# A two-layer cross-attention block on eight cores: no warm-up products on TensorE beyond the first query product

## The chip, the cores and the metric

The kernel runs on the 8 NeuronCores of one Trainium2 chip. Each core takes two of the 16 batch items ("lanes" 0 and 1) and shares nothing with the others while it runs. The time is the device time in microseconds of the slowest core. Each core shows in the profile a granted clock of TensorE (PE): 1.0 in a stretch is 2.4 GHz, 0.5 is 1.2 GHz.

## What is computed

The reference, cut to its steps (E = 256 features, 16 heads of 16, S = 256 tokens, FF = 1024):

```
# layer 0: x attends to ctx, one 16x16 weight for all heads, mask along the keys
q, k, v = heads(x) @ wq, heads(ctx) @ wk, heads(ctx) @ wv
a = softmax(where(mask == 0, -1e20, q k^T) / sqrt(E)) v
x = layernorm(a @ w_out + b_out + x)
x = layernorm(relu(x @ w_ff1 + b_ff1) @ w_ff2 + b_ff2 + x)
# layer 1: self-attention with a 256x256 mask, cross-attention to ctx, feed-forward
h = layernorm(x);  x = x + attention(h, h, h, mask1) @ sa_wo + sa_bo
h = layernorm(x);  x = x + attention(h, ctx, ctx) @ ca_wo + ca_bo
h = layernorm(x);  return x + relu(h @ ff_w1 + ff_b1) @ ff_w2 + ff_b2
```

So each lane passes three attentions (numbered 0, 1, 2 in the kernel) and two feed-forward parts.

## The kernel before

**Steps and their order.** The work is cut into some hundred named steps, each with a kind, an attention number and a lane: `("max", 1, 0, hs, j, t)` is one score product of attention 1, lane 0. `merge` (line 338 on) plans them on a model of the engines, with costs from `COSTS`, and yields for every engine a fixed list of steps (`BY["tensor"]`, `BY["vector"]` and so on) and planned start times. Each engine walks its list in that order; semaphores hold a step until its operands are there. TensorE never changes the order of its list, so a step that waits holds all behind it.

**An attention of one lane.** The queries and keys are put by DMA into stacked tiles (`q_stack`, `k_stack`). A first pass of 16 score products (`max`, L1214, 128x512 outputs) goes to VectorE, which takes the row maxima (L1078). In two halves the negated maxima (`ng`, L1092 to L1098) are turned by PE (`nm`, L1331), copied by ScalarE (L966) and sent by a DMA of SyncE (L786) into rows of `q_stack`. A second pass of 16 score products (`exp`, L1219) then has the maximum taken off in the product itself; ScalarE takes the exponential (L992) and PE multiplies by the values (`pv`, L1381). VectorE divides and turns the result back (L1104 to L1118). In attention 1 each score product is preceded by a bias product (L1205) for the mask. There are five PSUM banks for scores and two for all other products (`dense_ps`).

**Around it.** A layer norm is VectorE statistics (L1132, L1134, L1141), a power on GpSimd (L883) and a scaling on VectorE (L1162); PE turns the result (`th`, L1297), ScalarE applies gain and shift (L972) and VectorE splits it in a high and a low part (`tc` L1062, `tl` L1065). Projections and the first feed-forward product are split products (L1173); the second feed-forward product is L1360, the output projection L1341. Lanes 0 and 1 are interleaved in the lists.

**Warm-up products.** `warm_in` is a 128x128 tile of zeros (bf16, set at L998). A warm-up product (`warm_up`, L1223 to L1227) multiplies it by itself, repeated to 512 columns, into a PSUM bank that no step holds; nobody reads the result and no semaphore counts it. They are issued at three places:

- `WARM_FIRST` = 7 at the start, before the constants are there (L1242);
- `WARM_NEXT` = 4 after the first small product, before the first query weight is ready (L1247);
- in the loop over `BY["tensor"]`, ahead of a step, as many as `WARMERS[step]` says (L1252 to L1256). `spare_bank` picks the bank, that of the next dense or score step whose earlier user is planned to be done; if it has an earlier user, PE first waits for it (`bank_left`), which the step itself would do later.

`warmers` (L493 on) fills `WARMERS` from the planned times. It keeps a running lack of PE work and gives each step as many products as the lack holds, at most `WARM_MOST`:

```
    for start, end, _, x in taken:
        lack = max(0.0, lack + WARM_SHARE * (start - now))
        count[x] = min(WARM_MOST, int(lack / WARM_US))
        ...
                    spare = spare_bank(step) if WARMERS[step] else None
                    if spare:
                        if spare in BEFORE:
                            bank_left(BEFORE[spare])
                        warm_up(WARMERS[step], score_ps[:, BANK[spare]] if is_score(spare) else product(spare))
```

The counts that come out: 12 ahead of the first score product of attention 0 (lane 0), 16 ahead of that of attention 1, five each in a few gaps behind a set of maxima, one to four elsewhere.

Of the kernel before, what the change touches and what calls it, by code (L numbers as in the profile page):

```python
# [69 lines left out]
PIECES = {"ff1": FF // PIECE, "qkv": 3 * FT * E // PIECE}  # L70
SPLIT_OF = {n: f"qkv{n[1]}" for n in QKV}

WARM_US, WARM_SHARE, WARM_MOST, WARM_FIRST, WARM_NEXT = 0.22, 0.55, 40, 7, 4
SIZES = {"dense": 2, "score": 5, "probs": 2, "turn": 1}


# [1394 lines left out]
```

## Time and profile before

| | |
|---|---|
| runs | 241.4, 243.75 and 256.14 us; median 243.75 us |
| the profiled execution | 242.8 us |
| its span on the slowest core (core 6) | 241.2 us |
| spans of the eight cores | 235.3 to 241.2 us |
| PE busy on core 6 | 216.8 us (90%) |
| VectorE (DVE) busy | 149.9 us (62%) |
| ScalarE (ACT) busy | 88.5 us (37%) |

The span runs from the first to the last instruction of a core; the execution's own time is 1.6 us longer than the longest span. Busy PE counts the warm-up products like any others, and counts a product as busy until its modelled end, so it says little on how much of the array's time is used. The clock of a stretch stands in the views as `PEclk`.

### The profile page before, as it was taken

To read this page: it belongs to the slowest core of one execution; us is meant where nothing else is said; L and a number is where in the kernel's file an instruction comes from. 1 tells how busy PE (TensorE), PEld (TensorE's weight loads), DVE (VectorE), ACT (ScalarE), POOL (GpSimd) and SP (SyncE) were. 2 spreads that over 40 slices of the span, in tenths; PEclk is the share of its full clock that TensorE was granted. 3 is DMA by queue.
4 is the path that set the end of the run, shared out by engine and by line. 5 is a ranking of instruction groups with operands and counts; after the bars stand their busy time and mean duration, and the time that the engine had idled before them with its cause. 6 is when DMAs were issued, how large, how long until landed. Compare 5 with 4: busy or idle time off the path is not lost.

```text
span 241.2 us, 3959 instructions; the slowest of 8 cores (235.3 to 241.2 us)
## 1 busy us (share of the span) xinstructions
PE 216.8 (90%) x1441; PEld 152.9 (63%) x1441; DVE 149.9 (62%) x325; ACT 88.5 (37%) x182; POOL 85.2 (35%) x140
## 2 busy tenths in 40 slices
PE   8549999788899889697999999998999999999995
PEld 3225556455788778247775677774576566688974
DVE  6429989656632734795846877477956977652001
ACT  5421636356150512012464064511286066341320
POOL 6354065859587755878010003103100003030000
PEclk9989999999999999997999999999999999999999
DMA  6794169430540164440561000332103000000001
GB/s 113 218 285 137 65 120 254 142 118 8 161 146 0 51 147 123 157 154 7 163 251 32 3 3 3 125 143 88 48 5 132 3 3 3 0 3 22 22 3 43
DMA packets 9362, 21.12 MB, mean 88 GB/s; under 512 B 1716, under 2 KB 2660, under 8 KB 9088
## 3 DMA queue, kind: packets, MB, share of 16 engines
q0 software_dynamic: 2896, 10.75, 16.0%
q1 hardware_dynamic: 4400, 6.70, 8.9%
q10 hardware_dynamic: 2048, 3.43, 4.3%
q8 instruction: 12, 0.20, 0.3%
q14 instruction: 6, 0.05, 0.1%
HBM read 10.45 MB, written 0.52 MB: 46 GB/s over the span
## 4 chain that ended last, share of the span: by engine, by line
PE 44%; DVE 18%; issue 16%; DMA 11%; ACT 5%; POOL 4%; SPq 1%; ACTq 0%; DVEq 0%; POOLq 0%
PE dense_ps L1173 12%; PE dense_ps L1360 11%; DVE m_tok L1078 10%; PE pv_ps L1381 6%; DMA q_stack<-nmT 4%; PE score_ps L1219 4%; DMA q_stack<-qT 4%; PE score_ps L1205 4%; PE dense_ps L1341 2%; PE score_ps L1214 2%; DMA probs<-in_ctxT 2%; ACT probs L992 2%; DVE hx L1162 2%; POOL rstd L883 2%; SPq L754 1%
## 5 line engine op out<-in xcount | busy, mean ns | idle before, releaser
L1078 DVE TENSOR_REDUCE m_tok<-score_ps 128x2 f32<-128x512 f32 x96 | 58.7, 683 | 11.3 <-PE score_ps L1214 11.0
L992 ACT ACTIVATE probs<-score_ps 128x512 f32<-128x512 f32 x96 | 49.2, 607 | 36.6 <-PE score_ps L1219 36.6
L1214 PE MATMUL score_ps<-k_stack,q_stack 128*128 128x512 f32 x96 | 40.9, 514 | 5.0 <-DMA q_stack<-qT 4.2
L1219 PE MATMUL score_ps<-q_stack,k_stack 128*128 128x256 f32 x192 | 37.6, 327 | 2.1 <-DMA q_stack<-nmT 1.8
L883 POOL TENSOR_TENSOR rstd<-vare,minus_half 128x2 f32<-128x2 f32 x10 | 7.6, 758 | 81.9 <-DVE vare L1141 81.9
L1219 PEld LDWEIGHTS score_ps<-q_stack,k_stack 128*128 128x128 f32 x192 | 29.6, 191 | 7.4 <-DMA q_stack<-nmT 2.3
L1226 PE MATMUL dense_ps<-warm_in 128*128 128x512 bf16 x109 | 32.6, 406 | 1.8 <-DVE warm_in L998 1.0
L1125 DVE TENSOR_TENSOR y<-dense_ps,res 128x256 f32<-128x256 f32 x20 | 8.5, 425 | 35.6 <-PE dense_ps L1360 24.1
L1360 PE MATMUL dense_ps<-ff_w,hid 128*128 128x256 f32 x128 | 28.7, 381 | 0.6 <-ACT hid L980 0.6
L1214 PEld LDWEIGHTS score_ps<-k_stack,q_stack 128*128 128x128 f32 x96 | 18.6, 202 | 13.6 <-issue 6.6
L1360 PEld LDWEIGHTS dense_ps<-ff_w,hid 128*128 128x128 f32 x128 | 23.9, 190 | 4.9 <-ACT hid L980 1.0
L980 ACT ACTIVATE hid<-dense_ps,col 128x256 f32<-128x256 f32 x32 | 13.4, 471 | 35.2 <-PE dense_ps L1173 35.2
L1173 PE MATMUL dense_ps<-hT,ff_w 128*128 128x256 f32 x192 | 25.0, 286 | 0.9 <-DVE hT L1062 0.6
L1173 PEld LDWEIGHTS dense_ps<-hT,ff_w 128*128 128x128 f32 x192 | 23.6, 188 | 2.5 <-issue 1.5
L1381 PE MATMUL pv_ps<-probs,v_ones 128*32 128x256 f32 x384 | 24.2, 383 | 0.0
L1226 PEld LDWEIGHTS dense_ps<-warm_in 128*128 128x128 bf16 x109 | 9.8, 102 | 14.1 <-issue 6.0
L1381 PEld LDWEIGHTS pv_ps<-probs,v_ones 128*32 128x32 f32 x384 | 10.7, 109 | 9.5 <-issue 2.8
L1205 PE MATMUL score_ps<-bias_qk,ident_bf 128*128 128x512 bf16 x32 | 12.4, 389 | 2.3 <-DMA q_stack<-qT 2.3
L972 ACT ACTIVATE turned<-dense_ps,gain 128x256 f32<-128x256 f32 x16 | 8.2, 568 | 16.7 <-PE dense_ps L1297 9.0
L1341 PE MATMUL dense_ps<-o_w,attn 128*128 128x256 f32 x48 | 12.1, 391 | 2.2 <-DVE attn L1118 1.9
L1162 DVE TENSOR_SCALAR hx<-y,mv,rstd 128x256 f32<-128x256 f32 x16 | 9.5, 637 | 5.2 <-POOL rstd L883 5.2
L833 POOL TENSOR_TENSOR ff_w<-ff_w 128x256 fp32r<-128x256 f32 x16 | 12.0, 752 | 1.3
(99 smaller groups left out, 259.7 us busy)
## 6 DMA issues: line engine op xcount, KB each, us to landing
q_stack<-qT ACTq DMA_DIRECT2D x12, 256.0 KB, 2.5
ff_w<-in_ff POOLq DMA_DIRECT2D x4, 512.0 KB, 7.4
ff_w<-in_ff POOLq DMA_DIRECT2D x2, 1024.0 KB, 7.6
k_stack<-kT SPq DMA_DIRECT2D x16, 128.0 KB, 2.3
q_stack<-qT SPq DMA_DIRECT2D x6, 256.0 KB, 2.9
ff_w<-in_qkv POOLq DMA_DIRECT2D x2, 768.0 KB, 6.3
k_stack<-ctxT SPq DMA_DIRECT2D x8, 128.0 KB, 4.2
row<-in_rows POOLq DMA_DIRECT2D x2, 512.0 KB, 5.9
```

The costliest lines, as they stand in the source:

```text
L980: last = nc.scalar.activation(hid[:, m], d[:, f], ACT.Relu, bias=col[:, c:c + 1])
L992: nc.scalar.activation(probs[:, use % 2, 2 * kt + k::4], score_ps[:, BANK[step]], ACT.Exp, scale=HD ** -0.5).then_inc(probs_ready.sem, 1)
L1078: nc.vector.tensor_reduce(m_tok[:, s, hs, t, j::HSLOTS], score_ps[:, BANK[step]], AX.X, ALU.max).then_inc(max_taken.sem, 1)
L1162: nc.vector.tensor_scalar(hx[:, s, t], y[:, s, t], mv[:, s, t, 0:1], rstd[:, s, t:t + 1], ALU.subtract, ALU.mult).then_inc(ln_done.sem, 1)
L1173: mm = nc.tensor.matmul(ps, w(a, k), mov(b, k), start=(n == 0 and k == 0), stop=(n == 2 and k == FT - 1))
L1205: nc.tensor.matmul(bank_, ident_bf[:], bias.to_broadcast([P, 2, S]), start=True, stop=False)
L1214: return nc.tensor.matmul(bank_, q_stack[:, s, slot, P * t:P * t + P], k_stack[:, s, :, slot], start=(l != 1), stop=True)
L1219: mm = nc.tensor.matmul(bank_[:, h], k_stack[:, s, h, slot, P * kt:P * kt + P], q_stack[:, s, slot], start=(l != 1), stop=(l != 1 or h == 1))
L1226: nc.tensor.matmul(into.rearrange("p a (b q) -> p (a b) q", q=P), warm_in[:, 0], warm_in[:].to_broadcast([P, 4, P]), start=True, stop=True)
L1341: mm = nc.tensor.matmul(d[:, 0], attn[:, s, f, P * t:P * t + P], o_w[:, l, f], start=(f == 0), stop=(f == FT - 1))
L1360: mm = nc.tensor.matmul(d[:, 0], hid[:, k, P * t:P * t + P], ff2_w[:, l, k], start=(k == 0), stop=(k == NF - 1))
L1381: mm = nc.tensor.matmul(pv_ps[32 * j:32 * j + 32, turn % SIZES["turn"], g % 2], v_ones[:, s, kt, SLOTS * h + 2 * g + k, :], probs[:, PROBS ...
```

## The change

One constant: at most 0 warm-up products ahead of a step, in place of at most 40.

```
-WARM_US, WARM_SHARE, WARM_MOST, WARM_FIRST, WARM_NEXT = 0.22, 0.55, 40, 7, 4
+WARM_US, WARM_SHARE, WARM_MOST, WARM_FIRST, WARM_NEXT = 0.22, 0.55, 0, 7, 4
```

`WARMERS[step]` is then 0 for every step, so the branch on `spare` is never entered: no `bank_left` of a spare bank, no warm-up product in the loop. The 7 and 4 products ahead of the loop stay. Nothing else is touched: the plan of the steps does not know of warm-up products, so every list keeps its order.

## Rows read from the trace of the kernel before

**Rows 1.** Spans and mean granted clocks of four of the cores.

```profile
core 1: 235.3 us, clock 0.984
core 2: 235.5 us, clock 1.000
...
core 5: 236.2 us, clock 0.999
core 6: 241.2 us, clock 0.986
```

**Rows 2.** The chain that ended last, by engine, from the page (core 6).

```profile
PE 44%; DVE 18%; issue 16%; DMA 11%; ACT 5%; POOL 4%; SPq 1%; ACTq 0%; DVEq 0%; POOLq 0%
```

**Rows 3.** The warm-up products' line, core 6: count, ns min/median/max, first and last start.

```profile
L1226 PE MATMUL dense_ps<-warm_in x109: 379/379/634, 1.0 to 230.4; 128*128 128x512 bf16 x109
L1226 PE MATMUL score_ps<-warm_in x9: 379/379/389, 24.9 to 170.8; 128*128 128x512 bf16 x9
```

**Rows 4.** Timeline of PE, core 6: start, us, product, count [idle before <-what ended it].

```profile
83.04 0.60 PE L1226 MATMUL dense_ps<-warm_in 128*128 128x512 bf16 x2
85.29 0.63 PE L1297 MATMUL dense_ps<-consts,hx 128*128 128x128 f32 x4 [1.65 <-DVE hx L1162]
85.76 3.62 PE L1360 MATMUL dense_ps<-ff_w,hid 128*128 128x256 f32 x16
...
95.54 3.63 PE L1226 MATMUL dense_ps<-warm_in 128*128 128x512 bf16 x16
101.50 0.38 PE L1205 MATMUL score_ps<-bias_qk,ident_bf 128*128 128x512 bf16 x1 [2.33 <-DMA q_stack<-qT]
...
107.09 1.25 PE L1226 MATMUL dense_ps<-warm_in 128*128 128x512 bf16 x5
110.34 0.38 PE L1331 MATMUL dense_ps<-consts,nm_tok 128*16 128x128 f32 x2 [2.00 <-DVE nm_tok L1098]
```

**Rows 5.** Core 6, then core 5: windows of the same 24 products plus first bias product.

```profile
110.48:114.93 4.45, 4.45 (x27) 4.41 (x25) 1.51 (x3) 1.22 (x3) 3.80 (x8) 0.62 0.04 14
...
106.41:109.34 2.93, 2.93 (x26) 2.88 (x24) 1.52 (x3) 1.21 (x3) 2.69 (x6) 1.00 0.04 11
```

**Rows 6.** Core 1, then core 2: first bias product of attention 1 to first projection after it.

```profile
97.01:106.87 9.86, 8.51 (x34) 4.18 (x34) 9.07 (x16) 1.02 (x2) 9.16 (x16) 0.83 0.32 103
...
97.31:106.26 8.95, 7.01 (x33) 3.27 (x34) 8.88 (x16) 1.02 (x2) 8.31 (x14) 1.00 0.34 113
```

**Rows 7.** Timeline of PE, core 1: two bias products of that stretch at the lower clock.

```profile
99.55 0.63 PE L1205 MATMUL score_ps<-bias_qk,ident_bf 128*128 128x512 bf16 x1
...
100.41 0.65 PE L1205 MATMUL score_ps<-bias_qk,ident_bf 128*128 128x512 bf16 x1
```

**Rows 8.** Timeline of DVE, core 6: eight row maxima.

```profile
102.71 4.86 DVE L1078 TENSOR_REDUCE m_tok<-score_ps 128x2 f32<-128x512 f32 x8
```

**Rows 9.** Windows of cores 4 and 6, then where both reach the same product.

```profile
14.00:24.00 10.00, 7.64 (x24) 5.01 (x25) 6.69 (x13) 0.60 (x1) 6.16 (x11) 0.66 0.52 144
...
14.00:24.00 10.00, 7.61 (x27) 4.77 (x27) 6.77 (x13) 0.97 (x2) 6.18 (x11) 0.83 0.61 191
...
56.93 0.85 PE L1381 MATMUL pv_ps<-probs,v_ones 128*32 128x256 f32 x12
...
56.90 0.85 PE L1381 MATMUL pv_ps<-probs,v_ones 128*32 128x256 f32 x12
```

**Rows 10.** Timeline of PE, core 6: the projection ahead of lane 0's exponentials of attention 2.

```profile
173.26 1.56 PE L1173 MATMUL dense_ps<-qkv_w,ctxT 128*128 128x256 f32 x12
```

**Rows 11.** The 40 slices of the span, core 6: tenths of each in which PE is busy.

```profile
PE   8549999788899889697999999998999999999995
```

**Rows 12.** The chain in order of time, core 6: warm-up products named on it.

```profile
30.14 0.54 PE dense_ps L1226 x2
...
204.81 0.66 PE dense_ps L1226 x3
...
223.95 0.43 PE dense_ps L1226 x2
```

## The prediction

> **What bounds the kernel now.** I read the spans and clocks of the cores first. Cores 2 and 5, with a granted clock of 0.999 to 1.000, end after 235.5 and 236.2 us; core 6, at 0.986, ends last, after 241.2 us [rows 1]. Core 1 has 0.984 and still ends at 235.3 us, so a lower clock alone does not make a core late; it matters where it falls. The reader is to see that the kernel already loses its full clock here and there, with the warm-up products in place.
>
> The chain of waits comes next: PE 44%, VectorE 18%, DMA 11%, and 16% that the profile cannot name [rows 2]. PE is the main engine of the chain, but not its only one: the chain changes hands at layer norms, at row maxima and at the DMAs into `q_stack`. Those hand-overs are where PE has nothing to do, and the warm-up products stand there.
>
> So the question has two halves: what PE time the removed products free on the chain, and what the clock does in the gaps that they leave. The timeline of PE answers the first, windows of the same products on cores of different clock the second.
>
> **What is removed.** The trace has 118 warm-up products [rows 3]; 11 stay (7 and 4 ahead of the loop), so 107 go. The step from one to the next is (3.63 - 0.38) / 15 = 0.217 us, from the 16 in a row [rows 4]; the 107 hold PE for 23.2 us. Nearly all of it is in front of a wait that does not move: behind the 16 at 95.54 PE idles 2.33 us more until the DMA into `q_stack` lands, behind the five at 107.09 it idles 2.00 us until VectorE has the negated maxima, behind the two at 83.04 1.65 us until the layer norm is there [rows 4]. Where such a group goes, PE waits longer for the same thing, and VectorE, ScalarE or the DMA hides it.
>
> Two groups I take to be on the path, since the chain names them [rows 12]. The two products at 223.95 stand between two streams of products: 2 x 0.217 = 0.43 us gained. The three at 204.81 take 0.66 us of the chain, but the values products behind them also need ScalarE's last exponentials; I count a third, 0.22 us. The pair at 30.14 (0.54 us) stands ahead of a score product whose operands come by DMA; I count nothing. Gain: 0.65 us. Bounds: 0.43 us, and 0.43 + 0.66 + 0.54 = 1.6 us. No wait is added; a `bank_left` of a spare bank is dropped, which the step itself does next. No DMA, and nothing on VectorE, ScalarE, GpSimd or SyncE, is touched or moved.
>
> **What the gaps do to the clock.** A fall can be priced because cores differ. Core 6 runs the 24 projection products behind the gap at 108 to 110.34 at a granted 0.62 in 4.45 us; core 5 runs the same at 1.00 in 2.93 us [rows 5]. A fall in front of work that PE bounds costs 1.52 us. In the score products of attention 1, core 1 (granted 0.83 over the stretch) takes 9.86 us from the first bias product to the projections, core 2 (1.00) 8.95 us [rows 6]: 0.91 us. There a pair of bias and score product takes 0.86 us at the lower clock [rows 7], against 4.86 / 8 = 0.61 us for one row maximum on VectorE [rows 8], so PE becomes the slower of the two, and part is caught up. In the first 57 us a fall costs nothing: core 4 has 0.66 between 14 and 24 us, core 6 0.83, and both reach the same product at 56.93 and 56.90 us [rows 9], since a slow DMA of maxima takes up the difference.
>
> Now gap by gap, for core 6, which sets the time.
>
> - *Start to 57 us.* The 12 products ahead of the first score product go. PE then idles until that product's DMA has landed. Taken: 0. Bounds: 0 by rows 9, 1.5 us if one fall landed before work that PE bounds.
> - *Layer norm at 83 to 85 us.* The idle of 1.65 us grows by 0.43 + 0.17 (the tail of the last one) to about 2.25 us, the size of the gaps at 99 and 108 us (2.33 and 2.00 [rows 4]), behind which some cores (1 and 6) have a lower clock and others (2 and 5) not [rows 5, 6]. So on one or more of eight cores it will fall, before the second feed-forward product of lane 1 (16 products in 3.62 us) and projections, PE-bound work that feeds both the next layer norm and the `q_stack` DMA. Taken: +1.5, the price of rows 5. Bounds 0 and 1.7.
> - *Wait for `q_stack`, 95.5 to 101.5 us.* The gap goes from 2.33 to 2.33 + 3.63 = 5.96 us, more than twice what lowered the clock on core 1. It should fall on every core; on core 6 it is at full rate there now, with 0.38 us for the first bias product [rows 4] against 0.63 [rows 7]. Taken: +0.9, rows 6. Bounds: 0, and 1.8 if all eight first products run at 0.86 instead of 0.61 us (8 x 0.25 = 2.0, less the warm first one).
> - *Negated maxima, 107 to 110.3 us.* 2.00 becomes 3.25 us. Core 6 has paid this fall already (rows 5). Taken: 0. Bounds: 0, and 1.5 if the lower clock lasts twice as long. Cores 2 and 5 pay 1.52 here for the first time.
> - *Attention 2 of lane 0, 162 to 173 us.* Without the products between them, PE has one score product per 0.61 us of VectorE, and then a wait. Half of a pair at the lower clock is 0.43 us, under 0.61, so the maxima themselves lose nothing; but the projection at 173.26 (12 products, 1.56 us [rows 10]) and the exponentials behind it would start cold. Taken: +0.8, halfway between 0 and the 1.5 of rows 5, since it falls on some cores only and the maxima's DMA hides a part. Bounds: 0 and 1.5.
> - *From 177 us on* PE is busy for 90% and more of every slice but the last [rows 11]; the products that go there are few, and I see no gap for the clock to fall in. Taken: 0.
>
> Sum on the profiled execution (242.8 us, that is 241.2 of span and 1.6 around it): 242.8 + 0 + 1.5 + 0.9 + 0 + 0.8 - 0.65 = 245.35, **245.3 us**. The median of the three runs shown, 243.75, lies 0.95 above that execution, with one run at 256.14; I forecast on the profiled one. All lower bounds give 242.8 - 1.6 = 241.2; all upper ones 242.8 + 1.5 + 1.7 + 1.8 + 1.5 + 1.5 - 0.43 = 250.4.
>
> The Trainium skill, "TensorE: Matmul & The Clock Gate", section "What's actually happening", says that for modelling the loss to the clock's ramp is under 1% of a typical kernel's span. By that all falls together would be worth at most 2.4 us here, and the sum would stay under 244.6. The trace does not agree: single falls cost 0.9 and 1.5 us, and a core has two already.
>
> **Rivals.**
>
> *All is hidden.* The prices come from comparing cores, and core 1 shows that a core can fall (0.984) and end first. If the gaps' falls land in time that VectorE or a DMA bounds, the freed PE time is what is left: 242.8 - 0.65 to 242.8 - 1.6, about 241.7 us. Against it: the gaps at 85 and 110 us are followed directly by PE-bound work.
>
> *The clock stays down (the other side of no change).* In the maxima of attentions 0 and 2 PE has 0.43 us of work per 0.61 us even at the lower clock. If that is too little to bring the clock back, it stays low until the maxima end, and whatever is threaded between them (query and value projections, exponentials, values products) runs at half speed in both lanes. The place is 163 to 177 us and 181 to 196 us: two more prices of 1.52 in attention 2, one more in attention 0, and the upper 1.8 in place of 0.9 for attention 1: 245.3 + 3 x 1.52 + 0.9 = 250.8, and about 250 with a part hidden. It decides from the point where PE is at the lower clock for the whole of lane 0's maxima at 164 to 170. The Trainium skill, same page, section "HAM oscillation — how this bites in real kernels", tells of a kernel where every burst between DMA waits starts cold. Here the gaps at 99 and 108 us do that on cores 1 and 6 and not on 2 and 5 [rows 5, 6], so the trace agrees in part.
>
> *The early DMAs shift.* The 5 us between the groups of cores arise mostly before 57 us, where waits for the DMA of maxima differ. If the lack of warm-up products lets early score products start at other moments, the slow group may come out like the fast one: 236.2 + 1.6 + 2.5 of the falls above, less part, 238 us. Nothing in the profile says that they should.
>
> *The change does not do what it says* can't be: the counts are 0, no product of the loop is left.
>
> **How the numbers follow.** Forecast (244 to 248): 0.50. All hidden, 241 to 244: 0.17. The clock stays down, about 250: 0.28. The early DMAs shift, 238: 0.05. The range runs from 241.5 to 250.0 us: it leaves out the third rival, a part of the first's low end and the second's tail. About 2% (4.9 us) is what a measurement of this kernel can tell from no change. The forecast and the hidden case lie within it: 0.67. Slower by over 2% is the second rival: 0.28. Faster is the third: 0.05.
>
> **What would show it.** L1226 with 11 products. Granted clock 0.5 right behind 101.5 on all cores; behind 85 us on several; at 110 us on nearly all. The 24 projection products at 4.4 to 4.9 us on cores 2 and 5 too. Mean clocks of 0.95 to 0.97 in place of 0.979 to 1.000. VectorE, ScalarE and DMA groups unchanged in count and mean. The prediction is wrong if the gap at 85 us keeps its clock on all cores, if a stretch at the lower clock runs through a whole set of maxima, or if milestones before 57 us move by more than 1 us on the slowest core.

## The result, and the profile after

The changed kernel takes 245.47 us (median of 12 runs, 243.99 to 246.1), the kernel before 242.38 us beside it (12 runs, 240.67 to 256.14). The ratio is 1.0111, 95% interval 1.0084 to 1.0138: 1.1% slower, which is less than the 2% that were called a measurable change. The one run at 256.14 us is a slow execution and does not enter the ratio. The forecast was 245.3 us.

The profiled execution takes 245.27 us. Four of its cores, as [rows 1]:

```profile
core 0: 243.7 us, clock 0.930
core 1: 243.3 us, clock 0.923
core 2: 238.6 us, clock 0.936
...
core 6: 238.8 us, clock 0.936
```

All eight clocks now lie between 0.923 and 0.950, and another core is the last. The spans still lie 5.1 us apart, and core 2 and core 0 differ by that much at clocks of 0.936 and 0.930, so the mean clock is still not what orders the cores.

The chain that ended last, by engine, from the page (as [rows 2]; now core 0), and the line of the warm-up products on core 0 (as [rows 3]):

```profile
PE 54%; DVE 19%; DMA 12%; ACT 7%; issue 4%; POOL 2%; SPq 1%; ACTq 0%; DVEq 0%; POOLq 0%
```

```profile
L1226 PE MATMUL dense_ps<-warm_in x11: 610/635/635, 1.0 to 5.8; 128*128 128x512 bf16 x11
```

PE's share of the chain grew by ten points although 107 products are gone. In part that is because real products take longer, as the next lines show; in part the chain is that of another core, and "issue" fell from 16% to 4%. Eleven warm-up products are left. The timeline of PE on core 0 through the gaps that the prediction priced (as [rows 4]):

```profile
84.84 0.92 PE L1297 MATMUL dense_ps<-consts,hx 128*128 128x128 f32 x4 [2.53 <-DVE hx L1162]
85.56 5.06 PE L1360 MATMUL dense_ps<-ff_w,hid 128*128 128x256 f32 x16
...
102.70 0.59 PE L1205 MATMUL score_ps<-bias_qk,ident_bf 128*128 128x512 bf16 x1 [5.76 <-DMA q_stack<-qT]
102.72 0.99 PE L1214 MATMUL score_ps<-k_stack,q_stack 128*128 128x512 f32 x1
...
106.29 0.39 PE L1205 MATMUL score_ps<-bias_qk,ident_bf 128*128 128x512 bf16 x1
106.33 0.58 PE L1214 MATMUL score_ps<-k_stack,q_stack 128*128 128x512 f32 x1
...
112.49 0.59 PE L1331 MATMUL dense_ps<-consts,nm_tok 128*16 128x128 f32 x2 [2.83 <-DVE nm_tok L1098]
112.73 2.91 PE L1173 MATMUL dense_ps<-hT,qkv_w 128*128 128x256 f32 x12
...
174.95 2.60 PE L1173 MATMUL dense_ps<-qkv_w,ctxT 128*128 128x256 f32 x12
...
195.68 2.64 PE L1219 MATMUL score_ps<-q_stack,k_stack 128*128 128x256 f32 x10 [0.57 <-DMA q_stack<-nmT]
198.12 0.63 PE L1331 MATMUL dense_ps<-consts,nm_tok 128*16 128x128 f32 x2
...
209.22 1.07 PE L1381 MATMUL pv_ps<-probs,v_ones 128*32 128x256 f32 x16 [0.42 <-ACT probs L992]
```

The sixteen products at 85 us take 5.06 in place of 3.62 us. A pair of bias and score product takes 0.99 us behind the wait at 102.7 and 0.58 us from 106.3 on. The first twelve projections behind 112.5 take 2.91 us, the twelve of attention 2 at 175 take 2.60 in place of 1.56 [rows 10]. Core 3 of the same execution has the same idle time in front of the layer norm's product, and keeps its clock:

```profile
84.18 0.63 PE L1297 MATMUL dense_ps<-consts,hx 128*128 128x128 f32 x4 [2.53 <-DVE hx L1162]
84.64 3.62 PE L1360 MATMUL dense_ps<-ff_w,hid 128*128 128x256 f32 x16
```

The whole span in stretches, from the start of one named product to the start of the next, read off PE's timeline on every core of the two profiled executions. The stretch of the 24 projections ends with the second bias product behind them, so it holds one pair of bias and score product (0.46 us) more than the windows of [rows 5]. Means of the eight cores in us:

| stretch | before | after | |
|---|---|---|---|
| start to the 16 products at 85 | 83.90 | 83.67 | -0.23 |
| these 16 products, to the projection behind them | 3.27 | 4.50 | +1.23 |
| that projection to its second twin | 4.89 | 4.88 | -0.01 |
| from there to the 24 projections at 110 (score products of attention 1, lane 0) | 16.79 | 17.64 | +0.85 |
| these 24 projections and the pair behind them | 3.96 | 4.87 | +0.91 |
| from there to the projection at 160 | 45.44 | 45.44 | 0.00 |
| that projection (12), to the first score product of attention 2 | 3.07 | 2.31 | -0.76 |
| attention 2, lane 0, to the exponentials' second half | 17.63 | 18.32 | +0.69 |
| from there to lane 1's exponentials at 194 | 11.77 | 11.72 | -0.05 |
| these, to the values products at 200 | 6.08 | 6.62 | +0.54 |
| values products, to the output projection at 210 | 10.11 | 10.08 | -0.03 |
| to the second feed-forward product at 218 | 7.21 | 7.21 | 0.00 |
| that product, to the next first one at 225 | 7.26 | 6.82 | -0.44 |
| from there to the end | 17.17 | 17.17 | 0.00 |
| sum (mean span) | 238.54 | 241.24 | +2.70 |

Five rows got longer, all behind a gap, 4.22 us together; the two large gains are in places that have to be told apart. One of them, -0.44, was forecast (the pair at 223.95, [rows 12]). The other, -0.76, was not.

### The profile page after: what moved, and what is told of

Read it like the earlier page. It is cut to its first block, busy times and chain, and to the rows that moved or that the text cites. A ratio compares the mean times of both kernels' runs of the same rounds, so it can differ in the third digit from the quotient of the medians.

```text
span 243.7 us, 3745 instructions; the slowest of 8 cores (238.6 to 243.7 us)
## 1 busy us (share of the span) xinstructions
PE 204.8 (84%) x1334; PEld 150.8 (62%) x1334; DVE 149.8 (61%) x325; ACT 88.8 (36%) x182; POOL 85.3 (35%) x140
## 3 DMA queue, kind: packets, MB, share of 16 engines
q10 hardware_dynamic: 2048, 3.43, 4.1%
## 4 chain that ended last, share of the span: by engine, by line
PE 54%; DVE 19%; DMA 12%; ACT 7%; issue 4%; POOL 2%; SPq 1%; ACTq 0%; DVEq 0%; POOLq 0%
PE dense_ps L1173 13%; DVE m_tok L1078 12%; PE dense_ps L1360 12%; PE pv_ps L1381 7%; PE score_ps L1219 7%; DMA q_stack<-nmT 5%; ACT probs L992 5%; PE score_ps L1205 5%; DMA q_stack<-qT 5%; PE score_ps L1214 4%; PE dense_ps L1341 4%; DMA probs<-in_ctxT 2%; PE dense_ps L1297 1%; PE dense_ps L1331 1%; POOL rstd L883 1%
## 5 line engine op out<-in xcount | busy, mean ns | idle before, releaser
L1214 PE MATMUL score_ps<-k_stack,q_stack 128*128 128x512 f32 x96 | 42.3, 536 | 9.9 <-DMA q_stack<-qT 8.2
L1219 PE MATMUL score_ps<-q_stack,k_stack 128*128 128x256 f32 x192 | 39.6, 338 | 4.0 <-DMA q_stack<-nmT 3.4
L1219 PEld LDWEIGHTS score_ps<-q_stack,k_stack 128*128 128x128 f32 x192 | 31.0, 202 | 11.1 <-DMA q_stack<-nmT 5.3
L1360 PE MATMUL dense_ps<-ff_w,hid 128*128 128x256 f32 x128 | 30.2, 395 | 1.7 <-ACT hid L980 1.7
L1214 PEld LDWEIGHTS score_ps<-k_stack,q_stack 128*128 128x128 f32 x96 | 19.8, 214 | 18.9 <-issue 10.1
L1360 PEld LDWEIGHTS dense_ps<-ff_w,hid 128*128 128x128 f32 x128 | 25.1, 199 | 5.8 <-issue 1.2
L1381 PE MATMUL pv_ps<-probs,v_ones 128*32 128x256 f32 x384 | 25.1, 390 | 0.7 <-ACT probs L992 0.7
L1205 PE MATMUL score_ps<-bias_qk,ident_bf 128*128 128x512 bf16 x32 | 13.2, 412 | 5.8 <-DMA q_stack<-qT 5.8
L1341 PEld LDWEIGHTS dense_ps<-o_w,attn 128*128 128x128 f32 x48 | 9.0, 199 | 6.0 <-issue 4.4
L1205 PE MATMUL score_ps<-bias_kq,ident_bf 128*128 128x512 bf16 x32 | 12.5, 389 | 0.0
```

The lines of the kernel that those rows point to most:

```text
L1205: nc.tensor.matmul(bank_, ident_bf[:], bias.to_broadcast([P, 2, S]), start=True, stop=False)
L1214: return nc.tensor.matmul(bank_, q_stack[:, s, slot, P * t:P * t + P], k_stack[:, s, :, slot], start=(l != 1), stop=True)
L1219: mm = nc.tensor.matmul(bank_[:, h], k_stack[:, s, h, slot, P * kt:P * kt + P], q_stack[:, s, slot], start=(l != 1), stop=(l != 1 or h == 1))
L1341: mm = nc.tensor.matmul(d[:, 0], attn[:, s, f, P * t:P * t + P], o_w[:, l, f], start=(f == 0), stop=(f == FT - 1))
L1360: mm = nc.tensor.matmul(d[:, 0], hid[:, k, P * t:P * t + P], ff2_w[:, l, k], start=(k == 0), stop=(k == NF - 1))
L1381: mm = nc.tensor.matmul(pv_ps[32 * j:32 * j + 32, turn % SIZES["turn"], g % 2], v_ones[:, s, kt, SLOTS * h + 2 * g + k, :], probs[:, PROBS ...
```

## The experiments

Each kernel was timed against the kernel before on the same chip. "Fallen" is a core that runs the named stretch, as in the table above, at the lower clock: over 4.2 us for the 16 products at 85 (3.27 otherwise), over 4.2 us for the 24 projections with their pair (3.40 otherwise); by that the profiled execution of the changed kernel above has 6 and 8. For the kernels whose text has more lines than that of before, line numbers in the profile are one to five higher.

| run | ratio | 95% interval | cores fallen at 85 | at 110 |
|---|---|---|---|---|
| e5_none | 1.0100 | 1.0066 to 1.0134 | 4 of 8 | 8 |
| e1_gap85 | 1.0026 | 1.0000 to 1.0053 | 0 | 6 |
| e2_gap101 | 0.9999 | 0.9978 to 1.0020 | 2 | 4 |
| e3_att2 | 1.0025 | 1.0002 to 1.0048 | 6 | 5 |
| e8_rest | 1.0146 | 1.0108 to 1.0184 | 6 | 6 |
| e4_quarter | 1.0097 | 1.0065 to 1.0128 | 4 | 7 |
| e6_filled | 0.9982 | 0.9953 to 1.0011 | 0 | 0 |
| e7_shifted | 0.9925 | 0.9895 to 0.9954 | 0 | 1 |
| e10_meet | 1.0134 | 1.0082 to 1.0185 | 5 | 5 |
| e11_same_columns | 1.0074 | 1.0046 to 1.0102 | 3 | 5 |
| e9_apart | 0.9898 | 0.9856 to 0.9940 | 0 | 0 |
| e12_both | 0.9857 | 0.9831 to 0.9883 | 0 | 0 |

### The parts one at a time

The products of one place are kept, all others go. `e5_none` is the changed kernel once more.

```
+WARMERS = {x: n if 60 <= STARTS[x] < 95 else 0 for x, n in WARMERS.items()}                      # e1_gap85
+WARMERS = {x: n if 95 <= STARTS[x] < 110 else 0 for x, n in WARMERS.items()}                     # e2_gap101
+WARMERS = {x: n if 150 <= STARTS[x] < 194 else 0 for x, n in WARMERS.items()}                    # e3_att2
+WARMERS = {x: n if STARTS[x] < 60 or STARTS[x] >= 194 else 0 for x, n in WARMERS.items()}        # e8_rest
```

> Only the six warm-up products between 60 and 95 us (two each ahead of the second feed-forward product of lane 0, the first one of lane 1 and the turn at 85 us) are put back on the changed kernel. Theory (lower clock behind gaps): the 16 feed-forward products behind 85 us take 3.3 us on nearly all cores in place of 4.7 to 5.0 on six of them; the time falls from 245.5 to about 244.4 us (1.4 less, 0.3 back for the products themselves). Rival (the clock is off the path here, the loss is from elsewhere): within 0.4 us of 245.5, with or without the fall.

> Only the 16 warm-up products ahead of the first score product of attention 1 and the five ahead of the negated maxima behind it (95 to 110 us) are put back. Theory: the bias and score products from 101 us on run at full clock on most cores, the 24 projections behind 110 us take 2.9 to 3.4 us on some cores again; time about 244.5 us (1.0 less than 245.5). Rival (VectorE paces this stage, so the clock costs nothing): 245.5 within 0.4.

> Only the warm-up products of attention 2 (150 to 194 us) are put back. Theory: no lower clock at 168 to 176 and at 197 us; from the first score product at 165 us to the output projection at 205 us 1.8 us less than with none; time about 244.0 us. Rival (maxima on VectorE and the DMA of maxima hide it): 245.5 within 0.4; and if the products hold PE on the path, 246.

> The changed kernel itself once more, on the same chip as the next three, so that they can be compared with it: about 245.4 us; mean of the eight cores' spans 2.5 to 3 us above that of the kernel before; lower clock behind 101 and 110 us on every core.

> Only the warm-up products before 60 us and after 194 us are back, the fourth part of the removed ones beside those of the first three runs. Theory: falls there cost nothing or next to nothing, so this is the changed kernel with a few products more on PE: 245 to 246 us, mean of cores within 0.5 us of the changed kernel. Rival (each group of products brings back more than its own gap): 243 us.

Where products are kept, the clock holds behind them on all cores at 85 (`e1_gap85`) and in attention 2 (`e3_att2`), but in `e2_gap101` only on six of eight at 101 and on half of them at 110. In `e1_gap85` and `e3_att2` the gap at 101 costs what it costs in the changed kernel. In `e1_gap85`, core 0 (timeline of PE):

```profile
83.45 0.63 PE L1298 MATMUL dense_ps<-consts,hx 128*128 128x128 f32 x4 [1.65 <-DVE hx L1163]
83.92 3.62 PE L1361 MATMUL dense_ps<-ff_w,hid 128*128 128x256 f32 x16
...
99.62 0.59 PE L1206 MATMUL score_ps<-bias_qk,ident_bf 128*128 128x512 bf16 x1 [5.76 <-DMA q_stack<-qT]
...
109.68 2.63 PE L1174 MATMUL dense_ps<-hT,qkv_w 128*128 128x256 f32 x12
```

Six products, two of them right ahead of the turn at 85, decide over 1.4 to 1.7 us per fallen core there. In `e2_gap101` the first twelve projections take 1.68 us on core 0 again, and half of the cores keep the clock at 110. In `e3_att2` the projection ahead of lane 0's exponentials of attention 2 is back at 1.45 us (2.08 in the mean of the changed kernel), and lane 1's exponentials at 6.07 (6.62). `e8_rest`, which has products only before 60 us and after 194, gives nothing back: over the executions that enter the ratio the mean of the eight spans is 3.3 us above the kernel before, against 2.5 in `e5_none`. The pair at 223.8 us, back in place, is 0.43 of that.

The three parts do not add: single ones give back 0.7 to 0.9, 1.0 to 1.1 and 0.8 to 0.9 points of the 1.0 to 1.1 that are lost, each more than was expected of it. That the time is the largest of eight spans is not the whole reason. The means of the eight spans, over the executions that enter the ratios, lie 1.2, 0.2 and 0.8 us above the kernel before, against 2.5 with none, and do not add either. Which cores fall differs from kernel to kernel, also in gaps that a change does not touch: in `e2_gap101` attention 2 of lane 0 takes 17.85 us in the mean, against 18.32 in the changed kernel. Without a product at 85, the same idle of 2.52 to 2.54 us led to a fall on 2 cores of `e2_gap101`, 3 of `e11_same_columns`, 4 of `e5_none`, 5 of `e10_meet` and 6 of `e3_att2`. What decides it on a single core stays open.

### A quarter of the columns

All 107 products are back, each 128 columns wide in place of 512.

```
-                def warm_up(n, into):
+                def warm_up(n, into, small=False):
...
+                        if small:
+                            nc.tensor.matmul(into[:, 0, 0:P], warm_in[:, 0], warm_in[:, 0], start=True, stop=True)
+                            continue
...
-                        warm_up(WARMERS[step], score_ps[:, BANK[spare]] if is_score(spare) else product(spare))
+                        warm_up(WARMERS[step], score_ps[:, BANK[spare]] if is_score(spare) else product(spare), small=True)
```

> All 107 warm-up products are back, each with 128 columns in place of 512, so with the same instructions, bank waits and order, and a quarter of the array time. Theory (what counts is how much PE works in the gaps): the clock falls nearly as with none, mean granted 0.93 to 0.95, time 244.5 to 246 us. Rival (their presence or their bank waits order the engines better, whatever the clock): 242.4 us like the kernel before.

Core 0, timeline of PE:

```profile
91.79 1.07 PE L1227 MATMUL dense_ps<-warm_in 128*128 128x128 bf16 x16
97.75 0.58 PE L1205 MATMUL score_ps<-bias_qk,ident_bf 128*128 128x512 bf16 x1 [4.89 <-DMA q_stack<-qT]
```

As many instructions, but 4.89 us of idle time are left, and on every core the clock is down among the first score products behind it (3.02 to 3.42 us from the first bias product to the fourth, 1.9 at the full clock). The number of products does nothing here, the time that they fill does. Between the maxima of attention 2, where one small product stands between two score products, the clock held on seven of eight cores: the projection ahead of lane 0's exponentials takes 1.44 to 1.45 us there to the first exponential product and 1.81 on the eighth core. In the changed kernel it takes 1.40 us on three cores and 2.41 to 2.56 on five. On those seven cores the stretch of attention 2, lane 0, is 17.34 to 17.40 us, shorter than the 17.63 of the kernel before: in this place the narrow products kept the clock and held PE less.

### The gaps filled, and the unforeseen gain

`e6_filled` keeps the products of attention 2 and fills the three gaps almost to the end of the wait.

```
+WARMERS = {x: n if 150 <= STARTS[x] < 194 else 0 for x, n in WARMERS.items()}
+WARMERS.update({("th", 1, 0): 8, ("max", 1, 0, 0, 0, 0): 24, ("nm", 1, 0, 0): 12})
```

> Only the gaps where the clock fell get warm-up products, and more of them than before: 8 (before 2) ahead of the turn at 85 us, 24 (16) ahead of attention 1, 12 (5) ahead of the negated maxima at 110 us, attention 2 as before, all others none. Theory: no core has the lower clock between 80 and 190 us, so the falls that the kernel before still had at 98 to 104 and 109 to 115 us go too (0.25 and 0.56 us in the mean of the cores), the pair at 223.8 us saves 0.43: mean of cores 1.0 to 1.9 us under the kernel before, time about 240.8 us. Rival (those products only hold PE): like the kernel before or up to 1 us slower.

No core falls at 85, 101 or 110; five cores of the kernel before kept 3.40 us at 110, now all eight do. Yet the time is 241.67 us, a ratio of 0.998, where 240.8 us was expected. The stretch from the projection at 157 us to the first score product, 3.07 in the kernel before and 2.31 in the changed one, takes 3.43 us here. In that stretch ScalarE issues two DMAs into `q_stack`, and the score products wait for them. Core 0 of the kernel before, timeline of ScalarE's queue and PE, then the same of the changed kernel:

```profile
157.84 2.42 ACTq L748 DMA_DIRECT2D q_stack<-qT  x2
...
159.50 1.77 PE L1173 MATMUL dense_ps<-ctxT,qkv_w 128*128 128x256 f32 x12
...
163.04 1.17 PE L1214 MATMUL score_ps<-k_stack,q_stack 128*128 128x512 f32 x4 [1.32 <-DMA q_stack<-qT]
```

```profile
161.25 1.19 ACTq L748 DMA_DIRECT2D q_stack<-qT  x2
...
162.91 1.77 PE L1173 MATMUL dense_ps<-ctxT,qkv_w 128*128 128x256 f32 x12
...
165.18 1.15 PE L1214 MATMUL score_ps<-k_stack,q_stack 128*128 128x512 f32 x4 [0.50 <-DMA q_stack<-qT]
```

The two issues take 2.42 us in one and 1.19 us in the other, and the score products start 3.54 and 2.27 us after the projection. The DMA queues of core 0 of the kernel before in the 2.5 us of the issues (packets, MB, share) show one transfer there that is not data, a block of PE's own instructions:

```profile
q8 instruction: 1, 0.02, 3.3%
```

In the changed kernel the queue of instructions moves nothing in that time; its block came at 153.7 us. The page of before counts 12 such blocks, that of after 11: fewer instructions before a point mean that the block is loaded at another time. That they are PE's is read from their count: 12 in the kernels with 114 or more products on zeros, 11 in those with 86 or fewer. So the theory for the rest: the change also moved an instruction load away from a DMA issue.

`e7_shifted` tests it from the side of before: all products stay, and 40 of 128 columns more stand in the idle start, where PE waits anyway.

```
                         warm_up(WARMERS[step], score_ps[:, BANK[spare]] if is_score(spare) else product(spare))
+                    if step == ("max", 0, 0, 0, 0, 0):
+                        for _ in range(40):
+                            nc.tensor.matmul(product(spare)[:, 0, 0:P], warm_in[:, 0], warm_in[:, 0], start=True, stop=True)
```

> The kernel before with 40 more products of 128 columns in the idle start of PE (10 to 16 us), hidden behind the first DMA. They move PE's instruction stream by 80 entries, and with it the loads of instructions. Theory for the wait at 161 us (a load of PE's instructions meets the DMA into q_stack on most cores of the kernel before): the piece from the projection at 160.8 us to the first score product of attention 2 takes 2.3 us on all cores in place of 3.07 in the mean; mean of cores 0.5 to 0.8 us less, time about 241.7. Rival (that wait comes from the timing of weights' DMAs or from the clock): 3.0 to 3.1 us as before, time 242.4.

Core 0, timeline of ScalarE's queue and PE:

```profile
156.81 1.19 ACTq L748 DMA_DIRECT2D q_stack<-qT  x2
...
158.47 1.76 PE L1173 MATMUL dense_ps<-ctxT,qkv_w 128*128 128x256 f32 x12
...
160.74 1.15 PE L1214 MATMUL score_ps<-k_stack,q_stack 128*128 128x512 f32 x4
```

The load comes at 150.6 us on core 0, the second issue takes 0.61 to 0.63 us on all cores, and the stretch takes 2.26 to 2.32 us on all eight. The ratio is 0.9925: forty products more make the kernel faster. That is 1.8 us, more than the 0.7 expected, and the stretch gives only 0.78 of it. The profiled execution is also 1.45 us earlier at the 16 products at 85 us in the mean (82.45 against 83.90); whether the products at the start cause that stays open.

`e10_meet` and `e11_same_columns` test it from the side of the changed kernel: no products in the loop but 50 of 128 columns, or 25 of 256, in the idle start.

```
+WARMERS = {x: 1 if x == ("max", 0, 0, 0, 0, 0) else 0 for x in WARMERS}
...
-                        warm_up(WARMERS[step], score_ps[:, BANK[spare]] if is_score(spare) else product(spare))
+                        for _ in range(50):        # e10_meet
+                            nc.tensor.matmul(product(spare)[:, 0, 0:P], warm_in[:, 0], warm_in[:, 0], start=True, stop=True)
+                        for _ in range(25):        # e11_same_columns
+                            nc.tensor.matmul(product(spare)[:, 0:1, 0:256], warm_in[:, 0], warm_in[:].to_broadcast([P, 2, P]), start=True, stop=True)
```

> The changed kernel with 50 products of 128 columns in the idle start and none elsewhere in the loop. The falls of the clock at 85, 101, 110 and in attention 2 stay as in the changed kernel. Theory (instruction loads): the 50 instructions move the loads that the changed kernel has at about 173 and 194 us back to about 159 and 180 us, onto the two pairs of DMA issues of ScalarE; the second issue takes 1.2 to 1.9 us in place of 0.62, the stretch from the projection at 160 us to the first maximum 3.2 to 3.5 us in place of 2.3, and the one behind the second issue about 7.0 in place of 6.33: 1.7 us more than the changed kernel, a ratio near 1.017. Rival (it is the clock or the product's bank, not the loads): both stretches as in the changed kernel, 2.3 and 6.3, ratio 1.010.

> The control for the run with 50 products of 128 columns: 25 products of 256 columns in the same place, as many columns in half the instructions. Theory (instruction loads): the loads move half as far, to some time between the issues, so both stretches stay at 2.3 and 6.3 us and the ratio is that of the changed kernel, 1.010. Rival (the products at the start themselves, by the clock or the early DMAs): the same as with 50 products, whatever that is.

Core 0 of the run with 50, ScalarE's queue and PE, and the DMA queues from 159.9 to 162.4 us:

```profile
159.93 2.43 ACTq L749 DMA_DIRECT2D q_stack<-qT  x2
...
161.59 1.77 PE L1174 MATMUL dense_ps<-ctxT,qkv_w 128*128 128x256 f32 x12
...
165.18 0.83 PE L1215 MATMUL score_ps<-k_stack,q_stack 128*128 128x512 f32 x2 [1.83 <-DMA q_stack<-qT]
```

```profile
q8 instruction: 1, 0.02, 3.3%
```

Core 0 of the run with 25 products of twice the width:

```profile
155.89 1.19 ACTq L749 DMA_DIRECT2D q_stack<-qT  x2
...
157.55 1.76 PE L1174 MATMUL dense_ps<-ctxT,qkv_w 128*128 128x256 f32 x12
...
159.82 1.38 PE L1215 MATMUL score_ps<-k_stack,q_stack 128*128 128x512 f32 x5 [0.51 <-DMA q_stack<-qT]
```

With 50 products all eight cores take 3.18 to 3.60 us for the stretch, with 25 products of as many columns in all, all eight take 2.27 to 2.33. The columns at the start are the same, the clock in the stretch is too; the number of instructions ahead of it is not. The second part of the expectation, a longer second issue of lane 1, came on no core: it takes 0.61 to 0.63 us on all eight. On six cores the next load came 7.5 us behind that issue, and the stretch behind it took 6.3 us. On cores 6 and 7 the load began 2.4 and 2.3 us behind it, and the stretch took 8.09 and 8.04 us. Hence 1.0134 and not 1.017.

Attention 2 has two pairs of issues into `q_stack`, one of each lane. Over the second issue of both pairs, on eight cores of the fourteen profiled executions of this study (224 issues), 40 took 1.11 to 2.04 us. At each of these a load of PE's instructions began between 0.3 us ahead of the issue's start and 0.2 us behind it. The other 184 took 0.610 to 0.627 us, and none has a load in that time. The 40 are 5 in the kernel before, 6 in `e4_quarter` with its equal number of products, 15 in `e6_filled`, 8 in `e10_meet` and 6 in `e9_apart`. So the time of `e4_quarter` holds this wait and that of `e5_none` does not, and their equal ratios do not show equal falls.

The longer issue is not the whole of it. On four cores the load began 0.36 to 0.57 us behind the start of lane 0's second issue. The issue kept its 0.61 to 0.63 us, and the stretch was as long all the same, 3.34 to 3.73 us. Core 5 of the kernel before is one of them:

```profile
153.59 1.18 ACTq L748 DMA_DIRECT2D q_stack<-qT  x2
...
155.24 1.76 PE L1173 MATMUL dense_ps<-ctxT,qkv_w 128*128 128x256 f32 x12
...
158.97 1.76 PE L1214 MATMUL score_ps<-k_stack,q_stack 128*128 128x512 f32 x6 [1.52 <-DMA q_stack<-qT]
```

What these four have in common with the 32 stretched issues of lane 0 is the landing: 3.70 to 4.47 us after the second issue's start in all 36, and 2.49 to 2.53 us in the other 76 of 112. So the score products wait for data that land late. Two of the 76, cores 0 and 6 of `e8_rest`, still take 2.85 us for the stretch; why stays open.

The 0.3 us are no bound elsewhere, and a load that is moved can meet another transfer. In `e7_shifted` and `e12_both` it comes near the second issue of lane 1 in attention 1, at about 120 us. On fourteen of these sixteen cores that issue takes 0.64 to 1.60 us, with a load that began 0.43 to 1.32 us ahead of it; in the other twelve executions it takes 0.635 us or less, on core 0 of `e2_gap101` with a load 0.90 us ahead. It costs less there: the stretch from 110 to 160 us is 0.2 and 0.1 us longer than in the kernel before.

### Both together

`e9_apart` is the run with the filled gaps and 28 products more in the idle start, `e12_both` the same with 60.

```
+WARMERS = {x: n if 150 <= STARTS[x] < 194 else 0 for x, n in WARMERS.items()}
+WARMERS.update({("max", 0, 0, 0, 0, 0): 20, ("th", 1, 0): 8, ("max", 1, 0, 0, 0, 0): 24, ("nm", 1, 0, 0): 12})
...
+                        for _ in range(8):        # e12_both: 12 in the line above, 48 here
...
```

> As the run with only the gaps filled (8, 24 and 12 products at the three gaps, the kernel before's own ones in attention 2), with 20 products of 512 columns and 8 of 128 columns more in the idle start. Theory: two things set the difference between these kernels, the falls of the clock and where PE's instruction loads land; 28 instructions more at the start move the loads off ScalarE's DMA issues at 157 and 178 us. Then no core falls at 85, 101 and 110 us (3.27, 1.9 and 3.4 us for the three streams), the stretch from the projection at 157 us to the first maximum behind it takes 2.3 us (3.43 in the run with only the gaps filled) and the stretch behind the second issue 6.2 us (7.03 there): 1.9 us less, a ratio of 0.990. Rival (the loads are a bystander, and the wait there comes with PE's full clock or with the filled gaps): 3.4 and 7.0 stay, ratio 0.998.

> The kernel before's products in attention 2, 8, 24 and 12 products at the gaps at 85, 101 and 110 us, the 12 products in the idle start and 48 of 128 columns behind them; none elsewhere in the loop. Up to 157 us this has as many instructions on PE as the run with 40 products more than the kernel before, where the loads came at 148 to 151 us and the DMA issues kept 0.61 to 0.63 us; in the run with 20 and 8 products at the start most cores still met them. Theory (falls and loads together): no falls at the three gaps, loads at 148 to 151 us on all cores, the stretch from the projection at 157 us to the first maximum 2.3 us on all cores (3.26 in the mean of the run with 20 and 8), the one behind the second issue 6.2, the products at 223 us gone (6.82 in place of 7.26 us for that stretch): spans 1.0 us shorter than with 20 and 8 products, in the mean of the cores about 236.0, a ratio of 0.986 (0.982 to 0.990). Rival (what the one stretch loses comes back at the next wait, or the start decides): ratio 0.990 or above, with the first stretch at 2.3 us all the same.

`e9_apart` gave the time that was expected, but not for the reason given: the load left the second pair of issues (6.18 us on all cores behind it, 7.03 in `e6_filled`) and stayed on the first on seven of eight cores (3.26 us in the mean), on six of them with a longer issue. So the instructions have to be shifted further. `e12_both` does that. Core 0, timeline of PE and ScalarE's queue, and the spans of four cores:

```profile
82.31 0.63 PE L1302 MATMUL dense_ps<-consts,hx 128*128 128x128 f32 x4 [0.80 <-DVE hx L1164]
82.78 3.62 PE L1365 MATMUL dense_ps<-ff_w,hid 128*128 128x256 f32 x16
...
98.46 0.38 PE L1207 MATMUL score_ps<-bias_qk,ident_bf 128*128 128x512 bf16 x1 [0.56 <-DMA q_stack<-qT]
...
107.42 1.68 PE L1175 MATMUL dense_ps<-hT,qkv_w 128*128 128x256 f32 x12
```

```profile
154.60 1.19 ACTq L750 DMA_DIRECT2D q_stack<-qT  x2
...
156.26 1.77 PE L1175 MATMUL dense_ps<-ctxT,qkv_w 128*128 128x256 f32 x12
...
158.52 1.76 PE L1216 MATMUL score_ps<-k_stack,q_stack 128*128 128x512 f32 x6
```

```profile
core 0: 235.3 us, clock 1.000
core 1: 237.5 us, clock 0.993
...
core 4: 237.6 us, clock 0.986
...
core 6: 233.2 us, clock 0.999
```

238.78 us against 241.76: ratio 0.9857, interval 0.9831 to 0.9883, with 2.30 us for the stretch in the mean, 6.19 behind the second issue and no fall at the gaps. The mean span is 236.0 us, of which the start to 85 us gives 0.7 (83.22 against 83.90). This version beats both kernels, the kernel before by 1.4%.

## Why the prediction was right, step by step

The forecast was made for the last core, so its terms are compared first with the last cores of the two executions, core 6 before and core 0 after. The changed one is 2.52 us longer, against 2.55 forecast. Its main parts: start -0.20, the 16 products at 85 us +1.44, score products of attention 1 +1.02, the 24 projections -0.16, the wait at 160 us -0.87, attention 2 of lane 0 +1.11, lane 1's exponentials +0.70, the pair at 223.95 -0.43. The three falls that were taken are there, at 1.44, 1.02 and 1.11 us for 1.5, 0.9 and 0.8. Two of the parts, -0.87 and +0.70, are not in the prediction.

Two pieces of luck are in the number. The forecast named core 6 as the one that sets the time; core 6 itself ended 2.4 us earlier than before (241.2 to 238.8 us), since it reached 85 us 4.3 us earlier and kept its clock there, and core 0 took its place. And it started from the profiled 242.8 us. Against the median of twelve, 242.38, the measured change is 3.1 us, so the time 245.3 lies closer to 245.47 than the forecast change does to the measured one.

The rest goes by the means of the eight cores.

**The gain at 223.95** (0.43): measured 0.44, kept to the end.

**The three products at 204.81** (a third of 0.66 counted): nothing is kept. The values products come 0.66 us earlier, but half of them then wait 0.42 us for ScalarE's exponentials (the row at 209.22 above), and from their start to the output projection it takes 0.63 us longer. The step's caution was right, its third too much.

**Start to 57 us** (0): the slowest core is there 0.9 us earlier (57.0 to 56.1), the mean too; 0.6 is given back by the layer norms until 85, so -0.23 at 85.

**Gap at 85 us** (+1.5 on one or more of eight cores): six fell, by 1.4 to 1.7 us. The idle grew to 2.53 us, not 2.25. (The other two gaps came out at 5.76 and 2.83 us on core 0, for 5.96 and 3.25.)

**Gap at 101 us** (+0.9, on every core): every core fell, +0.85 in the mean, with part caught up by VectorE's pace, as forecast.

**Gap at 110 us** (0 for core 6, 1.5 for cores not yet fallen): all eight take 4.75 to 4.92 us; +0.91 in the mean, because three had paid already. Seven profiled executions have no product in either gap of 101 and 110 (the changed kernel, `e5_none`, `e1_gap85`, `e3_att2`, `e8_rest`, `e10_meet`, `e11_same_columns`). Thirteen of their 56 cores took 3.37 us or more from the second score product behind the wait at 101 to the fifth bias product; the other 43 took 2.6 to 3.2 us, and 1.9 is the full clock. The thirteen all kept the clock at 110 (3.39 to 3.40 us), the 43 all lost it: the two gaps are not independent.

**Attention 2, lane 0** (+0.8): +0.69. The rival "the clock stays down" decided from lane 0's maxima, and they came through: on core 0 the projection behind them was cold (2.60 us), the exponentials were not, and the lower clock did not last through both lanes. On three of the eight cores the clock was back before that projection (1.40 us to the first exponential product).

**From 177 us on** (0): this step failed, by 0.54. On five cores (seven in `e5_none`) the clock fell at lane 1's exponentials behind 194 us, where the five products at 192.5 us had stood. The page's tenths of PE show the busy share with those products in it, so a full tenth was no proof that no gap was there.

**What was missed:** the -0.76 at 160 us, from the instruction load. "No DMA, and nothing on VectorE, ScalarE, GpSimd or SyncE, is touched or moved" holds for the kernel's own DMAs, and not for the loads of PE's code. It and the missed +0.54 nearly cancel. So the sum was right with two errors of opposite sign in it, each smaller than the range allowed for. Of the signs named ahead, the mean clocks were missed as well: 0.923 to 0.950 for 0.95 to 0.97.

**The rivals.** "All is hidden" falls: the gaps at 85 and 110 are followed by PE-bound work, as was held against it. "The early DMAs shift" falls as a gain: the cores are nearly as far apart at 57 us as before (52.5 to 57.0, now 52.1 to 56.1), though it is other cores that are late. The Trainium skill's figure, under 1% of the span for the clock's ramp ("TensorE: Matmul & The Clock Gate", "What's actually happening"), was weighed and not taken; against `e12_both`, whose cores keep the clock in these places, the five stretches of the changed kernel are 5.0 us or 2.1% longer, so the measurement decides against it here.

## What to carry to other kernels

A product that computes nothing can pay for itself where it stands in front of a wait and PE-bound work follows behind that wait; what counts is how much of the wait it fills, and the price of leaving it out is read from a core of the same execution that has already lost its clock there. Price a change by its instructions too: adding or removing some fifty products on one engine moves the times at which that engine's code is loaded, and a load that meets another engine's DMA can cost nearly as much as a fall of the clock. With eight cores and gaps that fall on some of them only, repairs of single gaps do not add up, and each should be judged by its own stretch before its share of the total.

## What the runs showed of the hardware

In attention 2, a load of 16 KB of TensorE's instructions that began between 0.3 us ahead of ScalarE's second DMA issue of a pair and 0.2 us behind it went with 1.11 to 2.04 us for that issue in place of 0.61 to 0.63 (40 of 224 issues, no exception). In lane 0 there, loads from 0.3 us ahead to 0.6 us behind went with a landing at 3.70 to 4.47 us in place of 2.49 to 2.53, and with score products 0.6 to 1.5 us later (36 of 112). That the two share something is shown by moving the loads; what they share is not. The clock of PE fell or held behind the same idle of 2.52 to 2.54 us, on cores of the same execution.
